# Folded keys copied bank by bank, the output bias in another accumulation group, and the key bias added on the way out of PSUM

**Trace summary.** How to read it: one execution, slowest core, us unless ns; L and a number is a source line. 1 busy time by engine, 2 the same in 40 slices (tenths; PEclk the granted TensorE clock), 3 DMA queues, 4 the chain that set the end, 5 groups by cost and what they waited for, 6 DMA issues and landing times.

```text
span 582.0 us, 21038 instructions; the slowest of 8 cores (579.4 to 582.0 us)
## 1 busy us (share of the span) xinstructions
PE 416.3 (72%) x9060; PEld 345.7 (59%) x7844; DVE 471.5 (81%) x810; ACT 286.0 (49%) x578; POOL 337.2 (58%) x608
## 2 busy tenths in 40 slices
PE   0000000000378999999999999999999999999995
PEld 0000000000146788888888888888888888888874
DVE  1789978798965788888888888888887888888856
ACT  1000000000005776776767767767767767677662
POOL 7000000000017788888878888888887888878841
PEclk9999999999998999999999999999999999999999
DMA  8999999999912999899998899889899979999956
GB/s 234 333 349 347 345 320 343 346 340 336 344 57 49 171 219 251 218 225 230 215 231 232 218 230 230 227 197 241 213 240 234 226 201 230 213 232 233 222 151 202
DMA packets 82005, 140.80 MB, mean 242 GB/s; under 512 B 9586, under 2 KB 59124, under 8 KB 75764
## 3 DMA queue, kind: packets, MB, share of 16 engines
q1 hardware_dynamic: 80784, 138.45, 87.6%
q10 hardware_dynamic: 1124, 1.01, 0.8%
HBM read 76.50 MB, written 25.17 MB: 175 GB/s over the span
## 4 chain that ended last, share of the span: by engine, by line
PE 66%; DVE 2%; ACT 2%; issue 1%; POOL 0%; DVEq 0%; POOLq 0%; ACTq 0%
PE ps L705 56%; PE ps L714 6%; PE ps L828 5%; DVE folded_v L554 1%; ACT folded_k L663 1%; ACT folded_v L671 0%; ACT scores L677 0%; DVE pooled_b L490 0%; ACT kv L656 0%; DVE pooled_a L490 0%; POOL scores L364 0%; DVE pl L577 0%; DVE x_buf L583 0%; ACT ph L684 0%; DVE top L560 0%
## 5 line engine op out<-in xcount | busy, mean ns | idle before, releaser
L521 DVE BATCH_NORM_STATS2 stats<-stat_x 128x6 f32<-128x512 f32 x192 | 117.0, 676 | 31.4 <-DMA stat_x<-stat_source 31.4
L663 ACT ACTIVATE folded_k<-ps 128x1024 f32<-128x1024 f32 (+1 forms) x128 | 96.9, 809 | 92.5 <-PE ps L705 92.4
L554 DVE TENSOR_TENSOR folded_v<-ps,folded_v 128x768 f16<-128x768 f32 (+1 forms) x128 | 91.0, 752 | 23.5 <-ACT folded_v L671 23.5
L649 ACT ACTIVATE kh_a<-pooled_a 128x128 f16<-128x128 f32 x64 | 19.9, 312 | 183.4 <-DVE pooled_b L490 164.3
L705 PEld LDWEIGHTS ps<-ph,vw 96*128 96x128 f16 (+1 forms) x2048 | 77.4, 104 | 27.4 <-issue 26.1
L705 PE MATMUL ps<-wkv 128*128 128x384 f16 x70 | 14.8, 379 | 110.0 <-DVE stats L521 110.0
L705 PE MATMUL ps<-ph,vw 96*128 96x64 f16 (+1 forms) x2048 | 91.7, 196 | 1.2 <-DVE pl L577 1.0
L368 POOL TENSOR_TENSOR rstd<-spread,power 128x2 f32<-128x2 f32 x1 | 0.8, 840 | 154.0 <-DVE spread L536 154.0
L714 PE MATMUL ps<-pl,vw 96*128 96x64 f16 (+1 forms) x1024 | 82.2, 193 | 0.0
L705 PE MATMUL ps<-kv,wq 32*128 32x128 f32 x1536 | 75.9, 290 | 2.3 <-DVE folded_v L554 1.5
L671 ACT ACTIVATE folded_v<-ps 128x768 f16<-128x768 f32 (+1 forms) x128 | 76.4, 649 | 1.4 <-PE ps L705 0.9
(11 more groups left out here) (103 smaller groups left out, 969.2 us busy)
## 6 DMA issues: line engine op xcount, KB each, us to landing
stat_x<-stat_source SPq DMA_DIRECT2D x48, 1024.0 KB, 22.4
vw<-folded_v SPq DMA_DIRECT2D x384, 96.0 KB, 4.0
x_buf<-x SPq DMA_DIRECT2D x64, 384.0 KB, 6.2
y<-x_buf SPq DMA_DIRECT2D x63, 384.0 KB, 4.4
wkv<-Wkv ACTq DMA_DIRECT2D x1, 384.0 KB, 13.3
wq<-Wqt ACTq DMA_DIRECT2D x1, 256.0 KB, 16.5
y<-x_buf SPq DMA_DIRECT2D x1, 256.0 KB, 2.3
wo<-Wo ACTq DMA_DIRECT2D x1, 192.0 KB, 8.0
```

Source lines behind the costliest of these rows:

```text
L521: last = nc.vector.bn_stats(stats[span][:, at:at + 6], stat_x[k][:, BN * b:BN * b + BN])
L554: nc.vector.tensor_tensor(t[:, heads, 1], view, t[:, heads, 0], ALU.subtract).then_inc(v_fv, 1)
L663: last = nc.scalar.activation(to, given, ACT.Copy)
```

**Old kernel.**

| what | value |
|---|---|
| median of three runs | 584.9 us |
| the profiled execution | 583.7 us |
| its span (slowest core) | 582.0 us |
| TensorE matmul busy | 416.3 us (72%) |
| VectorE busy | 471.5 us (81%) |
| ScalarE busy | 286.0 us (49%) |
| GpSimd busy | 337.2 us (58%) |
| chain that ended last | TensorE 66%, VectorE 2%, ScalarE 2% |
| granted TensorE clock, all cores | 0.988 to 0.992 |

**Task.**

```python
x = x + _L0_conv_ref(_gn(x), Wq, bq, Wk, bk, Wv, bv, Wo, bo, rel_table)
# in _L0_conv_ref, on windows xq (64 tokens) and pooled xd (16 tokens):
q = (xq @ Wq + bq).reshape(b, nh * nw, NQ, NHEAD, HD).transpose(3, 0, 1, 2, 4)
k = (xd @ Wk + bk).reshape(b, nh * nw, NK, NHEAD, HD).transpose(3, 0, 1, 2, 4)
v = (xd @ Wv + bv).reshape(b, nh * nw, NK, NHEAD, HD).transpose(3, 0, 1, 2, 4)
attn = jnp.einsum('hbwpc,hbwqc->hbwpq', q * scale, k)
attn = attn + bias[:, None, None]
attn = jnp.where(mask, -jnp.inf, attn)
probs = jax.nn.softmax(attn, axis=-1)
out = jnp.einsum('hbwpq,hbwqc->hbwpc', probs, v)
out = out @ Wo + bo
```

**Change tried.** The folded keys leave PSUM in two pieces that TensorE signals one by one (slots 4 and 5, in banks 6 and 7, come first). The matmul that writes the output bias opens the group of head 4's folded value, in the middle of fold_keys, and no longer that of head 0 in fold_values. The two matmuls that added the key bias are gone with their constants; ScalarE moves keys and values in three activations of 128 columns, two of which add a bias per partition.

```diff
--- before.py
+++ after.py
@@ -92,7 +92,7 @@
 
 VALUE_SLOTS = (4, 2, 3, 5, 0, 1)
 
-BIASED = 0
+BIASED = 4
 
 
 def value_columns(h):
@@ -144,8 +144,7 @@
         wkv32, wkv16 = sb("wkv32", [128, 2, KV]), sb("wkv16", [128, 4, KV], F16)
         wq32, wo32 = sb("wq32", [128, 2, PX]), sb("wo32", [128, 2, C])
         value_bias = sb("value_bias", [128, 2])
-        key_bias32 = sb("key_bias32", [1, KV])
-        key_bias16 = sb("key_bias16", [128, KV], F16)
+        keys_bias = sb("keys_bias", [128, 2])
         out_bias32 = sb("out_bias32", [1, C])
         out_bias_hl = sb("out_bias_hl", [1, 2, C], F16)
         out_bias = sb("out_bias", [128, C], F16)
@@ -155,7 +154,7 @@
         minus_ident = sb("minus_ident", [128, 128], BF16)
         two_ident, mask_left, mask_left_last = (sb(n, [128, 128], F16)
                                                 for n in ("two_ident", "mask_left", "mask_left_last"))
-        ones_rows, ones_pairs = (sb(n, [128, 128], F16) for n in ("ones_rows", "ones_pairs"))
+        ones_pairs = sb("ones_pairs", [128, 128], F16)
         masks32 = sb("masks32", [128, 2, HK])
         masks16 = sb("masks16", [128, 2, HK], F16)
         bias32 = sb("bias32", [128, HK])
@@ -211,10 +210,11 @@
 
         def folded_key_views(n):
 
+
             to = folded_k[n % 2]
             return [(to[:, slots].rearrange("p h s (w n) -> p (h s) w n", n=NK),
                      acc(at, PX * (slots.stop - slots.start)).rearrange("p (s n w) -> p s w n", n=NK, w=WB))
-                    for slots, at in ((slice(0, 4), P_X), (slice(4, 6), P_X + 5 * PX))]
+                    for slots, at in ((slice(4, 6), P_X + 5 * PX), (slice(0, 4), P_X))]
 
         block = ctx.enter_context(nc.Block())
 
@@ -282,7 +282,6 @@
 
             for t in z_b:
                 done(nc.gpsimd.memset(t[CB:ZB, :], 1.0))
-            done(nc.gpsimd.memset(key_bias16[:], 0.0))
             done(nc.gpsimd.memset(out_bias[:], 0.0))
             done(nc.gpsimd.memset(power[:], -0.5))
             nc.gpsimd.memset(eps[:], EPS).then_inc(g_const, 1)
@@ -308,9 +307,6 @@
                     view = view[:, 1:2, :]
                 for off in (0, NQ):
                     select(view, [[0, view.shape[1]], [-1, NQ]], -off, 1, ALU.not_equal, fill)
-            done(nc.gpsimd.memset(ones_rows[:], 0.0))
-            for r in (0, 32):
-                done(nc.gpsimd.memset(ones_rows[r:r + 1, :], 1.0))
             done(nc.gpsimd.memset(ones_pairs[:], 0.0))
             for r in range(0, 128, 32):
                 done(nc.gpsimd.memset(ones_pairs[r:r + 2, :], 1.0))
@@ -423,10 +419,6 @@
                 done(nc.vector.tensor_copy(wkv16[:, 0:4:2, :], wkv32[:]))
                 done(nc.vector.tensor_tensor(wkv16[:, 1:4:2, :], wkv32[:], wkv16[:, 0:4:2, :], ALU.subtract))
                 dve.wait_ge(s_const, 16 * 5)
-                done(nc.vector.tensor_scalar(key_bias32[:], key_bias32[:], UP, None, ALU.mult))
-                dve.wait_ge(g_const, 1)
-                done(nc.vector.tensor_copy(key_bias16[0:1], key_bias32[:]))
-                done(nc.vector.tensor_tensor(key_bias16[32:33], key_bias32[:], key_bias16[0:1], ALU.subtract))
                 done(nc.vector.tensor_copy(masks16[:], masks32[:]))
 
                 done(nc.vector.tensor_scalar(bias32[:], bias32[:], 1.0 / SCALE, None, ALU.mult))
@@ -624,7 +616,7 @@
             for to, given in ((wo32, wo), (wkv32, wkv), (wq32, wqt)):
                 act.dma_start(to[:], given[:, :, :]).then_inc(s_weight, 16)
             act.dma_start(value_bias[:], bv[:, :]).then_inc(s_const, 16)
-            act.dma_start(key_bias32[:], key_bias[:, :]).then_inc(s_const, 16)
+            act.dma_start(keys_bias[:], key_bias[:, :]).then_inc(s_const, 16)
             act.dma_start(out_bias32[:], bo[:, :]).then_inc(s_const, 16)
             act.dma_start(bias32[:], rel_bias[:, :]).then_inc(s_const, 16)
             act.dma_start(masks32[:], masks[:, :, :]).then_inc(s_const, 16)
@@ -653,13 +645,25 @@
                 act.wait_ge(p_kv, n + 1)
                 if n >= 2:
                     act.wait_ge(p_fv, n - 1)
-                nc.scalar.activation(kv32[n % 2][:], acc(P_K, KV), ACT.Copy, scale=1.0 / UP).then_inc(a_kv, 1)
+                if n == 0:
+                    act.wait_ge(s_const, 16 * 5)
+                to = kv32[n % 2]
+
+                for part, bias in ((1, None), (2, 1), (0, 0)):
+                    cols = slice(KEYS * part, KEYS * part + KEYS)
+                    given = acc(P_K + KEYS * part, KEYS)
+                    if bias is None:
+                        last = nc.scalar.activation(to[:, cols], given, ACT.Copy, scale=1.0 / UP)
+                    else:
+                        last = nc.scalar.activation(to[:, cols], given, ACT.Identity, scale=1.0 / UP,
+                                                    bias=keys_bias[:, bias:bias + 1])
+                last.then_inc(a_kv, 1)
 
             def move_folded_keys(n):
-                act.wait_ge(p_fk, n + 1)
                 if n >= 2:
                     act.wait_ge(p_s, n - 1)
-                for to, given in folded_key_views(n):
+                for piece, (to, given) in enumerate(folded_key_views(n)):
+                    act.wait_ge(p_fk, 2 * n + piece + 1)
                     last = nc.scalar.activation(to, given, ACT.Copy)
                 last.then_inc(a_fk, 1)
 
@@ -747,9 +751,7 @@
                     for step, (s, t) in enumerate(operand):
                         times = mm_loaded if step == 1 else mm
                         last = times(o, wkv16[:, s, cols], t[:], start=first and step == 0,
-                                     stop=part == 1 and step == 4)
-                    if part != 1:
-                        last = mm(o, key_bias16[:, cols], ones_rows[:], stop=True)
+                                     stop=step == 4)
                 last.then_inc(p_kv, 1)
 
             def folded_key(n, h, part):
@@ -773,8 +775,13 @@
                     for h in TURNS[0]:
                         folded_key(n, h, part)
 
+                if n == 0:
+                    pe.wait_ge(s_bias, 16 * 8)
+                rows = head_rows(BIASED, CB)
+                mm(acc(value_columns(BIASED), C), ones_pairs[rows], out_bias[rows], start=True)
                 for h in TURNS[1]:
-                    folded_value(n, h)
+                    last = folded_value(n, h)
+                last.then_inc(p_fk, 1)
                 for part in range(2):
                     for h in TURNS[1]:
                         last = folded_key(n, h, part)
@@ -783,10 +790,6 @@
             def fold_values(n):
 
                 pe.wait_ge(a_fk, n + 1)
-                if n == 0:
-                    pe.wait_ge(s_bias, 16 * 8)
-                rows = head_rows(BIASED, CB)
-                mm(acc(value_columns(BIASED), C), ones_pairs[rows], out_bias[rows], start=True)
                 for h in TURNS[0]:
                     last = folded_value(n, h)
                 last.then_inc(p_fv, 1)
@@ -955,7 +958,7 @@
     shared = {"Wkv": chunks_of(np.concatenate([wk[:, :CA], wv[:, :CA], wk[:, CA:], wv[:, CA:]], axis=1)),
               "Wqt": chunks_of(query_side), "Wo": chunks_of(given["Wo"]), "bv": chunks_of(given["bv"]),
               "bo": given["bo"].reshape(1, C),
-              "key_bias": np.concatenate([bk[:CA], zero, bk[CA:], zero[:CB]]).reshape(1, KV)}
+              "key_bias": np.stack([bk[:CA], np.concatenate([bk[CA:], zero[:CB]])], axis=1)}
     shared = {n: np.ascontiguousarray(a) for n, a in shared.items()}
     shared["rel_bias"] = relative_bias(given["rel_table"])
     maps = []
```

**Forecast.** The prediction took folded keys, their copy by ScalarE and folded values to bound the steady tile. Its terms summed to 0.09 to 0.1 us saved a tile, times 64, about 6 us: 578.5 us, range 571 to 585.

**Effect.** Change in run time: +1.1%.

The changed kernel takes 1.0106 times the time before (95% interval 1.0071 to 1.0141). On 584.9 us that is about 6 us more, 591 us, with 4.2 to 8.2 us inside the interval. The runs that are compared took 592.3, 592.7 and 592.8 us, and those of the kernel before 584.4 to 585.8 us; their plain difference is about 7.5 us.

The account below looks back on a forecast made before the run.

Parts of the forecast that it names:

- what binds: Steady stage, 6.13 us a tile: the binding path is folded keys, then the 1.51 us copy, then folded values.
- the removed matmuls: Two key-bias matmuls a tile on TensorE, 0.12 us in all, mostly becoming a longer wait for folded_k, not gained.
- the three activations: ScalarE moving keys and values: three overlapped activations cost 0.15 to 0.35 us more than one, some absorbed by slack.
- the start of the copy: Folded-key copy released by the values of heads 4 and 5: starts 0.03 us earlier, at most 0.1.
- the gain in the folded values: Folded values without the output bias end earlier, by up to its 0.09 us weight load; counted as 0.06 us.
- The sum: All terms in the steady stage: 0.09 to 0.1 us a tile saved, times 64, about 6 us, giving 578.5 us.
- the strongest way to the other side: Two extra activations exceed the slack, adding 0.2 us a tile on the loop through VectorE, less gains: about 591 us.

**Why the prediction was wrong.**

**The cause.** The change is about 6 us slower mainly because the output-bias matmul was put between the folded keys of heads 0 to 3 and the values of heads 4 and 5, whose end releases ScalarE's copy of the folded keys. The copy is on the path: TensorE waits for it once a tile before it may overwrite the banks. With this move alone in the kernel before, a steady tile went from 6.13 to 6.19 us and the kernel ran 591.2 and 591.6 us, where the kernel before ran 583.7 to 588.8 us on the same chip. With the bias put back in the changed kernel, the ratio to before fell from 1.0106 (1.0071 to 1.0141) to 0.998 (0.9958 to 1.0003), and the tile from 6.19 to 6.08 us.

**Right: what binds.** The prediction put the path through folded keys, the copy to SBUF and folded values. Before and after, the copy's start is followed 1.57 us later by the folded values and those 3.35 us later by the next folded keys, so in the changed kernel a later copy is a longer tile by as much. With nothing changed but the copy in two pieces it held less exactly: the copy started 0.05 us earlier and the tile was 0.03 us shorter.

**Right: the removed matmuls.** It said that the 0.12 us of the two key-bias matmuls would mostly turn into waiting. With the key bias alone moved to ScalarE, TensorE's wait for the copy grew from 0.21 to 0.32 us and the tile stayed at 6.13 us.

**Right: the three activations.** It priced them at 0.15 to 0.35 us more than one, absorbed by slack. They cost 0.20 us on the loop through ScalarE and VectorE (first tiles: 5.87 to 6.07 us), and steady tiles, with 0.26 us to spare there (6.13 less 5.87), did not lengthen. In the changed kernel the first tiles take 6.15 us: its loop through VectorE is now only 0.04 us shorter than its steady tile.

**Wrong: the start of the copy.** The prediction gave it 0.03 us earlier, the bias ahead of the values already counted. It came 0.06 us later (1.27 us after the first folded key, 1.21 before). Two terms are in it. The signal behind the values of heads 4 and 5 was worth 0.05 us, measured with nothing changed but the copy in two pieces (1.16 us). The bias matmul ahead of these values cost 0.11 us, 1.27 against 1.16 us with it put back; a second one there cost 0.08 us more. The prediction doesn't say how its 0.03 us is made up. Its own figures give about that much: ends 0.11 us apart by the trace, less 0.09 us of weight load for the bias. Read so, the larger miss is the worth of the signal, 0.05 us and not 0.11, and the smaller one the bias, 0.11 us and not 0.09.

**Wrong: the gain in the folded values.** It counted 0.06 us a tile for taking the bias out of them. That gain is 0: from the start of the folded values to the next tile's first folded key it is 3.35 us with the bias and without. In the trace before, it started there at 406.04, and the values of heads 0 to 3, which lie on all four groups of 32 rows of the array, ran from 406.05 for 0.60 us; its removal brought none of what follows forward.

**The sum.** Instead of 0.09 us saved a tile, 0.06 us was lost: over 62 tiles 3.7 us, and 0.6 us more in two of the first tiles, which went from 5.87 to 6.15 us each. That is 4.3 us. The rest lies in single tiles that took longer than the steady one, most of them by less than 1 us, the longest (core 1 after) by 4.0 us. Added up from the fourth tile on, what they have above it is 6.67 us a core after (mean of cores 0 to 3, 6 and 7) and 3.34 us before (mean of all eight), 3.3 us more; on core 0 alone it is 5.4 and 4.1 us. The two parts make 7.6 us, close to the plain difference of the compared runs. What holds those tiles up stays open, and each mean is of one execution. With the bias put back in the changed kernel they still added up to 5.2 us, and with the bias alone moved to 4.8 us, so the move of the bias doesn't account for all of it.

**A number met by coincidence.** The prediction named as the strongest way to the other side that the two extra activations exceed their slack, for about 591 us. The time came out near that, but not by that way: the activations lengthened only the first tiles, and the steady ones grew by the bias.

**Why the place matters.** The values of heads 4 and 5 are last but for a few folded keys, which run on other rows of the array; the bias sits on head 4's rows, directly ahead of head 4's value. In the trace the first weight loads of the two values started together before, 0.46 us after the first folded key (403.72). After, one started at 0.46 us (407.21) and the other 0.11 us later (407.32), beside the start of the bias matmul. The rows of a trace don't name heads; the late one must be head 4's, which stands behind the bias. The last value matmul ends 0.10 us later by it (1.16 us after the first folded key, 1.06 before), while the last folded key ends only 0.02 us later. Issued ahead of the folded keys instead, the bias overlaps them, and the copy starts after 1.16 us as if it weren't there.

The Trainium skill, "TensorE: Matmul & The Clock Gate", section "The mechanism", has it that a weight load overlaps running matmuls only when it goes to other rows of the array. The trace agrees in that one load came later and the other did not. It doesn't show the load waiting for the end of the bias matmul: it is recorded from 407.32 to 407.50, inside the 407.32 to 407.56 of that matmul, and ends of matmuls are modelled there. That the shared rows are the reason is argued, as no run puts the bias on other rows at this place. The bias at the head of the folded values also stood directly ahead of a matmul on its own rows, and cost nothing; no run here shows why.

The place ahead of the folded keys costs nothing, but the bias most likely can't simply stand there. The Trainium skill, "PSUM — Partial Sum Buffer", section "The four PSUM rules", says that the first matmul of a group clears the accumulation state of its whole bank, in the partitions that it writes, so that a group left open in that bank overwrites instead of adding. With the bias ahead of all folded keys, head 2's keys begin a group in bank 6 while the bias waits there for head 4's value. In the changed order the value of head 4 follows the bias with nothing of bank 6 between. No run here isolates that rule.

**What to carry to other kernels.**

Where one engine waits for a signal of another, even a small matmul ahead of the signalled one can delay it, here by 0.11 us a tile, and may cost nothing a few instructions earlier or later. So when work is moved, price it at the new place with no less than the figure used at the old one, and look at the trace whether its removal there frees anything. Price an earlier signal by when the engine that waits can start, not by the ends of matmuls alone. Take the parts of a change one by one: here two parts together would have been a small gain or none (0.998), and the third turned it into a loss.

**What was not expected of the hardware.**

One 32x192 matmul, loaded in 0.09 to 0.10 us, had different prices by its place: 0.11 us a tile ahead of the values of heads 4 and 5 where they are signalled, 0 ahead of the folded keys, 0 at the head of the folded values.

Also, an earlier signal need not bring what the trace's ends suggest. Before, the last value of heads 4 and 5 ends 0.11 us ahead of the last folded key by the trace (404.32 and 404.43), yet signalling behind it let the copy start only 0.05 us earlier. The ends of matmuls in a trace are modelled, and the start of the engine released is the safer mark. Behind a signal on the values the copy started 0.10 to 0.11 us after their modelled end (with the two pieces alone 404.32 to 404.42, in the changed kernel 407.91 to 408.02); behind a signal on the last folded key, before, it started 0.04 us after that key's.

With the bias alone moved, and the signal still behind the last folded key, the copy started 0.10 us after that key's end (1.18 and 1.28 us after the first folded key), but 0.12 us after the values' (1.16 us), much as behind their own signal. So it may be that the copy waits for the later of the two there. That would also say why the bias costs only 0.07 us at the copy's start in that kernel (1.28 against 1.21 us), and 0.11 us beside the two pieces: 0.05 us of it is covered by the folded keys. This is read from these runs and was not tested by one of its own.
